# Loops written out: the turns of a two-layer graph kernel and the chunks of its recurrence

## The chip, the cores and the metric

The kernel runs on one core of one Trainium2 chip. The time is the device time of that core in microseconds; of several executions the median is given. All times of instructions below come from one profiled execution.

## The reference

32 graphs of 256 nodes with 128 features each (x is 32 x 256 x 128, adj is 32 x 256 x 256, int32) pass four layers, each fed with the layer norm of x and added to x: a graph convolution with mean messages, a slice attention with a two-way state-space mixer inside, a graph attention, and a gated recurrence over the 256 nodes. The last one sets half of this case:

```python
def step(carry, xs):
    h, c = carry
    xi_t, xf_t, xg_t, xo_t = xs
    i_t = jax.nn.sigmoid(xi_t + h @ V_i)
    g_t = jnp.tanh(xg_t + h @ V_c)
    o_t = jax.nn.sigmoid(xo_t + h @ V_o)
    c_new = h * c + i_t * g_t
    h_new = o_t * jnp.tanh(c_new)
    return ((h_new, c_new), h_new)
(_, _), hs = lax.scan(step, (h0, c0), (xi, xf, xg, xo))
```

Each of the 256 steps needs the h of the step before, for all 32 graphs at once.

## The kernel before, in words

The program has three blocks. In each, every engine runs its own instruction stream, and the streams meet at semaphores only. `prepare` loads and folds the weights. `graphs` (L450 on) runs the first three layers, two graphs (a pair) at a time, so NP = 16 pairs. `recurrence` (L1533 on) runs the last layer.

**Graphs.** The work on a pair is cut into five phases (gnn, slc, hyd with dt and gate, att), and these into stages. A table written out by hand, ORDER, gives for each engine the order of its stages within a turn; LAG gives how many turns a phase runs behind the first one, and a stage marked with + one more. `run` (L185) issues the stages of turn k for the pairs that exist; `turns` (L193) issues all turns. There k is a Python number in the first turns, then the register of a loop of the engine (`Fori`), then again a number. The loop begins at last + 1, where last is the largest lag of that engine: at turn 4 for TensorE, GpSimd and SyncE, at turn 5 for VectorE and ScalarE; it ends after turn 15. The same stage functions serve both forms. With a number, semaphore values and addresses are constants; with a register, they are worked out by register operations of the engine ahead of the instruction that uses them. From turn 16 on phases run dry.

**Recurrence.** 64 chunks of 4 steps. TensorE holds the hidden state's product with the three recurrent matrices: for each step nine matmuls with the high part of h (L1786), three with its low part (L1791), on top of the input's product that it made a chunk ahead (L1762). ScalarE makes the three gates from PSUM (L1706 factor, L1708 addend, L1710 o_gate), VectorE the new cell state by a scan (L1655), ScalarE its tanh (L1712), VectorE the product with o_gate as a 16-bit part (L1661 h_parts) and in full (L1662), the rest (L1664), and the product of h and cell for the next step (L1665). Between steps, TensorE runs three idle matmuls (L1770, `keep_running`), and the engines do the layer norm, the transposes and the output of other chunks. GpSimd raises to a power (L1733, rstd), SyncE loads chunks four ahead and stores finished ones.

Each engine runs chunks 0 to 3 with a Python number, chunks 4 to 59 as 14 turns of a loop of four chunks, and chunks 60 to 63 with a number again (`all_chunks`, L1571, and a copy of it for VectorE). `s[...].at(name, c)` gives a semaphore and the value that it has once the event `name` of chunk c has happened. Ahead of the scan stand two waits, L1649 or L1651 (the product L1665 of the step before, on VectorE itself) and L1653 with L1654 (the gate L1708 of ScalarE); ahead of h_parts stands one, L1660, and in step 0 of a chunk another, L1659:

```python
dve.wait_ge(*s["rec_act"].at(f"g{k}", c))
V.tensor_tensor_scan(out=cell[:].rearrange("p b e -> p (b e)"), data0=factor[:].rearrange("p b e -> p (b e)"),
...
if k == 0 and exists(c - 2):
    dve.wait_ge(*s["rec_out_pe"].at("rows", c - 2))
dve.wait_ge(*s["rec_act"].at(f"tanh_c{k}", c))
V.tensor_tensor(h_parts[:, 0, :], o_gate[:], tanh_c[:], ALU.mult).then_inc(*rec.give(f"h_high{k}"))
```

Of the kernel before, what the change touches and what calls it, by code (L numbers as in the profile page):

```python
# [33 lines left out]
NP = B // 2  # L34
# [11 lines left out]
CHUNKS = N // STEPS  # L46
# [137 lines left out]
def run(engine, stages, k):  # L184

    for phase, stage, late in ORDER[engine]:
        i = k - LAG[phase] - late
        if isinstance(k, int) and not 0 <= i < NP:
            continue
        stages[phase, stage](i)  # L190


def turns(eng, engine, stages):  # L193

    last = max(LAG[phase] + late for phase, _, late in ORDER[engine])
    for k in range(last + 1):
        run(engine, stages, k)
    with eng.Fori(last + 1, NP) as k:
        run(engine, stages, k)
    for k in range(NP, NP + last):  # L200
        run(engine, stages, k)


# [246 lines left out]
def graphs(nc, t_in, w, bank, X, x3_dram, decay_dram, first_x_loaded, x_loaded, large_loaded):  # L450

    with ExitStack() as ctx:
# [83 lines left out]
        with nc.Block() as block:  # L536
            @block.sync
            def _(sp):
# [23 lines left out]
                def load_decay(i):  # L562
# [3 lines left out]
                    for b in range(2):  # L566
# [3 lines left out]
                sp.wait_ge(cleared, CLEARED)  # L570
                sp.dma_start(decay_lines, dec[0:2 * NP, :]).then_inc(decay_cleared, 16)
                turns(sp, "sync", {("att", "stats"): load_att, ("gnn", "stats"): load_gnn, ("att", "add"): store,
                                   ("dt", "decay_out"): store_decay, ("dt", "decay_in"): load_decay})
                sp.wait_ge(x3_stored, 16 * 2 * NP)

            @block.vector
            def _(dve):
# [367 lines left out]
                def att_add(i):  # L945
                    dve.wait_ge(*att.at("elu", i))
                    V.scalar_tensor_tensor(out=x_of(i), in0=fin[:, 0, :], scalar=-1.0, in1=x_of(i), op0=ALU.add, op1=ALU.add
                                           ).then_inc(*att.give("x"))

                turns(dve, "vector", {  # L950
                    **{(p, "moments"): (lambda i, p=p: layer_moments(p, i)) for p in LAYER_NORMS},
                    **{(p, "var"): (lambda i, p=p: layer_var(p, i)) for p in LAYER_NORMS},
# [580 lines left out]
def recurrence(nc, w, bank, x3_dram, out):  # L1533
# [3 lines left out]
    Q = 4  # L1537
    C = STEPS * B
    with ExitStack() as ctx:
# [31 lines left out]
        def all_chunks(eng, chunk, before=None):  # L1571

            if before:
                before()
            for c in range(Q):
                chunk(c, c)
            with eng.Fori(1, CHUNKS // Q - 1) as turn:
                for q in range(Q):
                    chunk(turn * Q + q, q)
            for c in range(CHUNKS - Q, CHUNKS):  # L1580
                chunk(c, c % Q)

        def exists(c):
            return not isinstance(c, int) or 0 <= c < CHUNKS

        with nc.Block() as block:
            @block.sync
            def _(sp):
                def load(c, q):
                    if exists(c - Q):  # L1590
                        sp.wait_ge(*s["rec_out_dve"].at("sum", c - Q))
                    sp.dma_start(x_in[:, q, :], x3_tokens[bass.ds(c * C, C)]).then_inc(loaded[q], 16)

                def store(c, slot):
                    sp.wait_ge(*s["rec_out_dve"].at("sum", c))
                    sp.dma_start(out_tokens[bass.ds(c * STEPS, STEPS)], x_out[:, slot, :]
                                 ).then_inc(stored[slot], 16)

                def chunk(c, q):
                    if exists(c - 1):  # L1600
                        if exists(c + Q - 1):
                            load(c + Q - 1, (q - 1) % Q)
                        store(c - 1, (q - 1) % 2)

                def before():
                    for c in range(Q):
                        load(c, c)

                all_chunks(sp, chunk, before)
                store(CHUNKS - 1, (CHUNKS - 1) % 2)  # L1610
                for q in range(2):
                    sp.wait_ge(stored[q], 16 * CHUNKS // 2)

            @block.vector
            def _(dve):
                V = nc.vector
                rin, rec, rout = s["rec_in_dve"], s["rec_dve"], s["rec_out_dve"]

                def stats_of(c, q, turn):
                    dve.wait_ge(loaded[q], (turn + 1) * 16)  # L1620
                    V.bn_stats(stats[:, q, :], x_in[:, q, :]).then_inc(*rin.give("stats"))

                def var_of(c, q):
                    dve.wait_ge(*rin.at("stats", c))
                    dve.nop(nofuse=True)
                    V.bn_aggr(moments[:, q, :], stats[:, q, :]).then_inc(*rin.give("moments"))
                    dve.wait_ge(*rin.at("moments", c))
                    V.tensor_scalar(var[:, q:q + 1], moments[:, q, 1:2], LN_EPS, None, ALU.add).then_inc(*rin.give("var"))  # L1628

                def rows_of(c, q):  # L1630
                    dve.wait_ge(*s["rec_in_pool"].at("rstd", c))
                    if exists(c - 2):
                        dve.wait_ge(*s["rec_in_pe"].at("rowsT", c - 2))
                    V.tensor_scalar(rows[:, q % 2, 0:F - 1], x_in[:, q, 0:F - 1], moments[:, q, 0:1], rstd[:, q:q + 1],  # L1634
                                    ALU.subtract, ALU.mult).then_inc(*rin.give("rows"))

                def add_out(c, q):
                    dve.wait_ge(*s["rec_out_pe"].at("rows", c))
                    if exists(c - 2):

                        dve.wait_ge(stored[q % 2], stores_before(c, q))
                    V.tensor_tensor(x_out[:, q % 2, :], x_in[:, q, :], bank[7][:, 0:F], ALU.add).then_inc(*rout.give("sum"))

                def stores_before(c, q):
                    return (c // 2) * 16 if isinstance(c, int) else (c - q) * 8 + (q // 2) * 16

                def chunk(c, q, turn):
                    for k in range(STEPS):
                        h_now = hidden[:, q % 2, k, :]  # L1649
                        if k:  # L1650
                            dve.wait_ge(*rec.at(f"hc{k - 1}", c))  # L1651
                        elif exists(c - 1):
                            dve.wait_ge(*rec.at(f"hc{STEPS - 1}", c - 1))  # L1653
                        dve.wait_ge(*s["rec_act"].at(f"g{k}", c))  # L1654
                        V.tensor_tensor_scan(out=cell[:].rearrange("p b e -> p (b e)"), data0=factor[:].rearrange("p b e -> p (b e)"),  # L1655
                                             data1=addend[:].rearrange("p b e -> p (b e)"), initial=0.0, op0=ALU.mult, op1=ALU.add
                                             ).then_inc(*rec.give(f"c{k}"))
# [4 lines that stand above are left out]
                        V.tensor_tensor(h_now, o_gate[:], tanh_c[:], ALU.mult).then_inc(*rec.give(f"h{k}"))  # L1662
                        dve.wait_ge(*rec.at(f"h{k}", c))
                        V.tensor_tensor(h_parts[:, 1, :], h_now, h_parts[:, 0, :], ALU.subtract).then_inc(*rec.give(f"h_low{k}"))  # L1664
                        V.tensor_tensor(addend[:, :, 1], h_now, cell[:, :, 1], ALU.mult).then_inc(*rec.give(f"hc{k}"))  # L1665

                        ahead, slot = c + 2, (q + 2) % Q
                        if k == 0 and exists(c - 1):
                            add_out(c - 1, (q - 1) % Q)
                        if k == 1 and exists(ahead):  # L1670
                            stats_of(ahead, slot, turn + (q + 2) // Q)
                        if k == 2 and exists(ahead):
                            var_of(ahead, slot)
                        if k == 3 and exists(ahead):
                            rows_of(ahead, slot)

                dve.wait_ge(cleared, 5)
                for c in (0, 1):
                    stats_of(c, c, 0)
                    var_of(c, c)  # L1680
                    rows_of(c, c)
                for c in range(Q):
                    chunk(c, c, 0)
                with dve.Fori(1, CHUNKS // Q - 1) as turn:  # L1684
                    for q in range(Q):
                        chunk(turn * Q + q, q, turn)
                for c in range(CHUNKS - Q, CHUNKS):
                    chunk(c, c % Q, c // Q)
                add_out(CHUNKS - 1, (CHUNKS - 1) % Q)

# [162 lines left out]
```

## Time and profile before

| what | value |
|---|---|
| median of 3 runs | 1291.24 us (1288.67 to 1291.62) |
| the profiled execution, its own time | 1290.61 us |
| its span, first to last instruction | 1288.8 us |
| mean granted TensorE clock | 0.981 |
| busy: TensorE, VectorE, ScalarE, GpSimd | 1099.9, 946.7, 547.2, 335.5 us |
| data moved by DMA | 48.31 MB, mean 37 GB/s |
| instruction packets | 21 on queue 8, 21 on queue 14 |

The span is 1.8 us shorter than the execution's own time; what lies around it is not in the trace. The graphs' part ends near 836 us, and the recurrence fills the rest. TensorE's busy time counts pipelined matmuls, so it is not its rate. Register, branch and semaphore instructions are not in the busy times; they can be seen one line at a time, as those of an engine's sequencer (DVEq is VectorE's).

### The profile page before, as it was taken

The page shows a single profiled execution, that of the slowest core. Times are in us where ns is not written, and L with a number is a line of the kernel's source. Part 1 is how long each engine was busy: PE and PEld are TensorE (multiplying, and loading weights), DVE is VectorE, ACT ScalarE, POOL GpSimd, SP SyncE. Part 2 cuts the span into 40 slices and gives each one's busy share as a digit, 9 for nine tenths or more (in the row PEclk, how much of TensorE's full clock was granted, in tenths as well). Part 3 has the DMA queues.
Part 4 walks back from the last instruction along what each step waited for, and adds up shares of the span by engine and source line. Part 5 has one row for each costly group of instructions (what it writes and reads, how often), then busy time and mean ns, then how long its engine had stood idle before and what let it go on. Part 6 is the DMA issues. An engine that isn't in the chain of part 4 may idle for free. (4 is left out here: it accounts for less than half of the span.)

```text
span 1288.8 us, 33809 instructions
## 1 busy us (share of the span) xinstructions
PE 1099.9 (85%) x10145; PEld 839.4 (65%) x10145; DVE 946.7 (73%) x3723; ACT 547.2 (42%) x1883; POOL 335.5 (26%) x348
## 2 busy tenths in 40 slices
PE   5488999999999999999999997478888888788785
PEld 2367778778877878877887776345555555555553
DVE  1377988898898899889889865256666666666665
ACT  0134554554454455445445443233333333333333
POOL 1124434433433443443343332000000000000000
PEclk9999999999999999999999998689999999999998
DMA  8201021011101102101110101000000000000000
GB/s 252 83 17 51 18 59 41 17 58 43 46 26 58 41 17 58 41 21 53 57 42 18 43 26 42 9 21 18 20 20 17 20 20 18 18 20 19 18 20 14
DMA packets 55878, 48.31 MB, mean 37 GB/s; under 512 B 6391, under 2 KB 50683, under 8 KB 55836
## 3 DMA queue, kind: packets, MB, share of 16 engines
q1 hardware_dynamic: 49940, 39.64, 10.7%
q10 hardware_dynamic: 5896, 8.15, 2.0%
q8 instruction: 21, 0.34, 0.1%
q14 instruction: 21, 0.17, 0.0%
HBM read 39.12 MB, written 8.65 MB: 37 GB/s over the span
## 5 line engine op out<-in xcount | busy, mean ns | idle before, releaser
L1786 PEld LDWEIGHTS bank<-h_parts,v_rec 128*128 128x128 bf16 x2304 | 75.1, 96 | 177.7 <-DVE h_parts L1661 177.6
L1786 PE MATMUL bank<-h_parts,v_rec 128*128 128x32 f16 x2304 | 100.1, 178 | 89.5 <-DVE h_parts L1661 89.3
L1770 PE MATMUL bank<-v_rec 128*128 128x384 bf16 x759 | 165.5, 327 | 0.0
L1358 PE MATMUL bank<-statesT,w_in 128*128 128x128 f32 x1152 | 153.2, 278 | 4.7 <-ACT statesT L988 4.7
L1358 PEld LDWEIGHTS bank<-statesT,w_in 128*128 128x128 f32 x1152 | 142.0, 193 | 16.9 <-issue 9.5
L1733 POOL TENSOR_TENSOR rstd<-var,root 128x1 f32<-128x1 f32 x64 | 34.6, 540 | 398.1 <-DVE var L1628 398.1
L1706 ACT ACTIVATE factor<-bank 128x32 f32<-128x32 f32 x256 | 51.1, 200 | 203.5 <-PE bank L1791 203.5
L1655 DVE TENSOR_TENSOR_SCAN cell<-factor,addend 128x64 f32<-128x64 f32 x256 | 74.8, 292 | 73.8 <-ACT addend L1708 61.2
L1191 POOL TENSOR_TENSOR shares<-expo,ssum 128x512 f32<-128x512 f32 x64 | 71.9, 1125 | 190.3 <-DVE ssum L704 190.3
L1661 DVE TENSOR_TENSOR h_parts<-o_gate,tanh_c 128x32 f16<-128x32 f32 x256 | 49.2, 192 | 76.1 <-ACT tanh_c L1712 76.1
L1762 PE MATMUL bank<-rowsT,u_rec 128*128 128x128 f32 x384 | 91.4, 322 | 0.4 <-ACT rowsT L1700 0.4
L1712 ACT ACTIVATE tanh_c<-cell 128x32 f32<-128x32 f32 x256 | 58.8, 230 | 69.2 <-DVE cell L1655 69.2
L1770 PEld LDWEIGHTS bank<-v_rec 128*128 128x128 bf16 x759 | 70.0, 98 | 19.0 <-issue 0.3
L1320 PE MATMUL bank<-w_logits,rowsT_slc 128*128 128x512 f32 x128 | 67.1, 606 | 0.8 <-ACT rowsT_slc L988 0.7
L1329 PE MATMUL bank<-shares,rows_slc 128*128 128x512 f32 x128 | 61.9, 606 | 4.8 <-POOL shares L1191 4.8
L1017 ACT ACTIVATE expo<-expo 128x512 f32<-128x512 f32 x64 | 40.4, 631 | 53.6 <-DVE expo L687 53.6
L1463 PE MATMUL bank<-spread,sharesT 128*128 128x128 f32 x512 | 60.7, 277 | 1.4 <-ACT spread L1107 1.4
L1791 PE MATMUL bank<-h_parts,v_near 128*128 128x32 f16 x768 | 61.6, 181 | 0.0
L1440 PE MATMUL bank<-gated,w_out 128*128 128x128 f32 x512 | 59.9, 275 | 1.0 <-DVE gated L863 1.0
L1762 PEld LDWEIGHTS bank<-rowsT,u_rec 128*128 128x128 f32 x384 | 58.1, 192 | 3.5 <-ACT rowsT L1700 0.7
L1463 PEld LDWEIGHTS bank<-spread,sharesT 128*128 128x128 f32 x512 | 58.5, 192 | 1.7 <-ACT spread L1107 1.7
L1440 PEld LDWEIGHTS bank<-gated,w_out 128*128 128x128 f32 x512 | 58.5, 192 | 1.1 <-issue 1.1
(229 smaller groups left out, 2576.9 us busy)
## 6 DMA issues: line engine op xcount, KB each, us to landing
dec<-decay_scratch SPq DMA_DIRECT2D x32, 261.0 KB, 3.9
adj_a<-in_adj SPq DMA_DIRECT2D x16, 512.0 KB, 3.7
adj_t<-in_adj SPq DMA_DIRECT2D x16, 512.0 KB, 4.4
x_scratch<-X SPq DMA_DIRECT2D x32, 128.0 KB, 1.9
x_in<-x_scratch SPq DMA_DIRECT2D x64, 64.0 KB, 1.8
out<-x_out SPq DMA_DIRECT2D x64, 64.0 KB
w_in<-in_in_wT ACTq DMA_DIRECT2D x1, 2336.0 KB, 14.0
w_out<-in_hy_out_wT ACTq DMA_DIRECT2D x1, 1024.0 KB, 11.8
```

The source lines that it names most:

```text
L1191: Q.tensor_tensor(heads(shares[:, n, :]), heads(expo[:, n % 2, :]), broadcast(ssum[:, 1, n, :], 2, G), ALU.mult).then_inc(*s["slc_pool"].g ...
L1320: T.matmul(bank[3 - n % 2][:, :], rowsT["slc"][:, n * 128:(n + 1) * 128], pairs[:, :, ::-1] if n // 2 else pairs, start=True, stop=True).t ...
L1329: last = T.matmul(bank[3 - b][:, :], rows["slc"][:, 2 * b + k, :], shares[:, 2 * b + k, :], start=(k == 0), stop=(k == 1))
L1358: last = T.matmul(psum[:, (j % KT) * 128:(j % KT + 1) * 128], w["in"][:, k, j * 128:(j + 1) * 128], statesT[:, k, :], start=(k == 0), stop ...
L1440: last = T.matmul(bank[4][:, m * 128:(m + 1) * 128], w["out"][:, k, m * 128:(m + 1) * 128], gated[:, k, :], start=(k == 0), stop=(k == KT ...
L1463: last = T.matmul(bank[4][:, n * 128:(n + 1) * 128], sharesT[:, m, n * 128:(n + 1) * 128], spread[:, n // 2, m, :], start=(m == 0), stop=( ...
L1655: V.tensor_tensor_scan(out=cell[:].rearrange("p b e -> p (b e)"), data0=factor[:].rearrange("p b e -> p (b e)"), data1=addend[:].rearrange ...
L1712: S.activation(tanh_c[:], cell[:, :, 1], ACT.Tanh).then_inc(*rec.give(f"tanh_c{k}"))
L1762: last = T.matmul(gates[q % 2][g][:, 0:C], w["u"][:, g * F:(g + 1) * F], rowsT[:, q % 2, :], start=True, stop=False, skip_group_check=True)
L1770: T.matmul(bank[6][:, C:4 * C], w["v"][:, 0, 0:F], w["v"][:, n, :], start=True, stop=True)
L1786: T.matmul(gates[q % 2][g][:, k * B:(k + 1) * B], w["v"][:, share, g * F:(g + 1) * F], h_parts[:, 0, :], start=False, stop=True, skip_grou ...
L1791: T.matmul(gates[q % 2][g][:, k * B:(k + 1) * B], w["v_near"][:, g * F:(g + 1) * F], h_parts[:, 1, :], start=False, stop=True, skip_group_ ...
```

## The change

All loops of the engines go; every turn and every chunk is issued with a Python number. The stage functions, their order on each engine, the tiles and the sizes stay.

```diff
 def turns(eng, engine, stages):
 
     last = max(LAG[phase] + late for phase, _, late in ORDER[engine])
-    for k in range(last + 1):
-        run(engine, stages, k)
-    with eng.Fori(last + 1, NP) as k:
-        run(engine, stages, k)
-    for k in range(NP, NP + last):
+    for k in range(NP + last):
         run(engine, stages, k)
...
             if before:
                 before()
-            for c in range(Q):
-                chunk(c, c)
-            with eng.Fori(1, CHUNKS // Q - 1) as turn:
-                for q in range(Q):
-                    chunk(turn * Q + q, q)
-            for c in range(CHUNKS - Q, CHUNKS):
+            for c in range(CHUNKS):
                 chunk(c, c % Q)
...
                     stats_of(c, c, 0)
                     var_of(c, c)
                     rows_of(c, c)
-                for c in range(Q):
-                    chunk(c, c, 0)
-                with dve.Fori(1, CHUNKS // Q - 1) as turn:
-                    for q in range(Q):
-                        chunk(turn * Q + q, q, turn)
-                for c in range(CHUNKS - Q, CHUNKS):
+                for c in range(CHUNKS):
                     chunk(c, c % Q, c // Q)
                 add_out(CHUNKS - 1, (CHUNKS - 1) % Q)
```

## Rows read from the trace of the kernel before

**Rows 1.** The page's part 1: busy us, share of the span, instructions.

```profile
PE 1099.9 (85%) x10145; PEld 839.4 (65%) x10145; DVE 946.7 (73%) x3723; ACT 547.2 (42%) x1883; POOL 335.5 (26%) x348
```

**Rows 2.** Stretches of the recurrence: us from A to B, length, each engine's busy us.

```profile
core 0: us, PE busy (x) PEld busy (x) DVE busy (x) ACT busy (x) POOL busy (x), PEclk, DMA share, GB/s
843.80:847.60 3.80, 3.80 (x36) 2.52 (x34) 2.07 (x12) 1.52 (x10) 0.00 (x0) 0.51 0.00 0
872.40:1257.00 384.60, 309.42 (x3810) 199.08 (x3809) 248.14 (x1400) 148.22 (x954) 30.24 (x56) 1.00 0.07 19
1257.00:1281.00 24.00, 17.12 (x219) 10.94 (x217) 13.95 (x78) 8.53 (x57) 1.08 (x2) 1.00 0.05 13
```

**Rows 3.** The scan L1655: two stretches of the head, the loop, the tail.

```profile
L1655 DVE TENSOR_TENSOR_SCAN cell<-factor,addend x3: 291/292/293, 843.8 to 847.5; 128x64 f32<-128x64 f32 x3
...
L1655 DVE TENSOR_TENSOR_SCAN cell<-factor,addend x16: 291/292/293, 843.8 to 870.8; 128x64 f32<-128x64 f32 x16
...
L1655 DVE TENSOR_TENSOR_SCAN cell<-factor,addend x224: 291/292/293, 872.5 to 1255.3; 128x64 f32<-128x64 f32 x112
...
L1655 DVE TENSOR_TENSOR_SCAN cell<-factor,addend x16: 291/292/292, 1257.1 to 1284.1; 128x64 f32<-128x64 f32 x16
```

**Rows 4.** The timeline of step 0, in a looped and a straight chunk (start, us).

```profile
1188.17 0.20 ACT L1708 ACTIVATE addend<-bank 128x32 f32<-128x32 f32 x1
...
1188.40 0.29 DVE L1655 TENSOR_TENSOR_SCAN cell<-factor,addend 128x64 f32<-128x64 f32 x1 [0.25 <-ACT addend L1708]
...
1188.73 0.23 ACT L1712 ACTIVATE tanh_c<-cell 128x32 f32<-128x32 f32 x1 [0.26 <-DVE cell L1655]
...
1188.99 0.19 DVE L1661 TENSOR_TENSOR h_parts<-o_gate,tanh_c 128x32 f16<-128x32 f32 x1 [0.29 <-ACT tanh_c L1712]
...
1271.19 0.20 ACT L1708 ACTIVATE addend<-bank 128x32 f32<-128x32 f32 x1
...
1271.49 0.29 DVE L1655 TENSOR_TENSOR_SCAN cell<-factor,addend 128x64 f32<-128x64 f32 x1 [0.31 <-ACT o_gate L1710]
1271.81 0.23 ACT L1712 ACTIVATE tanh_c<-cell 128x32 f32<-128x32 f32 x1 [0.34 <-DVE cell L1655]
...
1272.14 0.19 DVE L1661 TENSOR_TENSOR h_parts<-o_gate,tanh_c 128x32 f16<-128x32 f32 x1 [0.36 <-ACT tanh_c L1712]
```

**Rows 5.** Lines L1654 and L1660 on VectorE's sequencer, 1229.6 to 1257 and to 1281.

```profile
L1654 DVEq ALU_OP  x12: 40/40/40, 1230.8 to 1255.0; - x12
...
L1654 DVEq EVENT_SEMAPHORE  x14: 21/21/21, 1257.0 to 1280.5; - x14
...
L1660 DVEq ALU_OP  x16: 40/40/40, 1229.6 to 1255.3; - x16
...
L1660 DVEq EVENT_SEMAPHORE  x4: 21/21/21, 1257.7 to 1279.3; - x4
```

**Rows 6.** Stretches from TensorE's first L1440 of turns 3, 4 and 10.

```profile
112.00:157.63 45.63, 44.20 (x359) 36.97 (x360) 38.06 (x125) 23.33 (x49) 18.90 (x17) 1.00 0.05 13
157.63:202.85 45.22, 44.07 (x361) 36.87 (x360) 40.34 (x131) 22.98 (x50) 18.17 (x17) 1.00 0.16 42
...
431.94:477.75 45.81, 44.20 (x362) 36.90 (x361) 41.16 (x132) 23.12 (x50) 18.53 (x17) 1.00 0.13 40
```

**Rows 7.** TensorE's idle time before L1494, in turn 4 and in turn 10.

```profile
  ACT vals L988: 2.0, 2
...
  ACT vals L988: 2.7, 2
```

**Rows 8.** DMA queues: 100 to 160 us, 250 to 700, 1257 to 1289 (packets, MB, share).

```profile
q8 instruction: 4, 0.07, 0.4%
...
q1 hardware_dynamic: 18080, 18.54, 14.0%
...
q8 instruction: 2, 0.03, 0.4%
```

## The prediction

> **What bounds the kernel now.** Three views, in this order. First the page's busy line: TensorE is busy 85% of the span [rows 1]. That average hides two stages, so I cut the span into stretches. In the graphs (to about 836 us) one turn is TensorE nearly without a gap: 44.20 of 45.81 us, VectorE 41.16 [rows 6]. In the recurrence nothing is full: TensorE 309 of 384.6 us, VectorE 248, ScalarE 148, at full clock [rows 2]. So the recurrence is bound by a chain of latencies: matmuls, gates on ScalarE, scan on VectorE, tanh on ScalarE, h_parts on VectorE, matmuls again. A delay in any handover of that chain is paid 256 times.
>
> Second, the same instruction in looped and in straight code. This kernel holds both forms already: chunks 0 to 3 and 60 to 63 are written out, 4 to 59 are looped. The scan L1655 runs once a step, so the distance of first and last start over the count less one is the step time. Looped: (1255.3 - 872.5) / 223 = 1.717 us. Straight tail: (1284.1 - 1257.1) / 15 = 1.80 us. Straight head: (870.8 - 843.8) / 15 = 1.80 us [rows 3]. The clock is 1.00 in the loop and in the tail up to 1281 us [rows 2], so it doesn't explain the difference. **Straight code is the slower one here, by 0.083 us a step.**
>
> Third, where in a step. Looped: the gate tanh L1708 ends at 1188.37 and the scan starts at 1188.40; tanh_c ends at 1188.96 and h_parts starts at 1188.99. Each handover takes 0.03 us. Straight, step 0 of a chunk: 1271.39 to 1271.49 and 1272.04 to 1272.14, 0.10 us each [rows 4]. The reader is to see that both handovers grew by 0.07 us and that each instruction kept its length. The scan has two waits: one for VectorE's own last product, long fulfilled, and one for ScalarE's gate, the late one (lines 1649 to 1654). An instruction carries one; the other stands ahead of it on VectorE's sequencer. Line 1654, the wait for the gate, is a separate EVENT_SEMAPHORE in the straight tail (x14), while the loop has a register operation of 40 ns there (x12, the rest fused) [rows 5]. So I read: in the loop the register operation takes the early wait and the scan itself carries the late one; in straight code the late wait stands alone, and the scan is dispatched only after it. L1660, the wait for tanh_c, has that form only four times in the tail, once per chunk [rows 5]: step 0 alone has a second wait there.
>
> **The change, part by part.**
>
> Recurrence. 56 chunks, 224 steps, go from looped to straight form. Each costs 1.80 - 1.717 = 0.083 us: 224 x 0.083 = +18.7 us. The pieces agree: 0.07 for every scan (224) and 0.07 for every fourth h_parts (56) make 0.07 x 280 = 19.6. The starts are rounded to 0.1 us, which over 15 intervals is 1.5 us on the sum: 17 to 20. Back edges and counters are in the 1.717 already, so nothing more is gained by removing them. Behind the waiting scan on VectorE stand h_parts, hidden and the two products; ScalarE's tanh and then TensorE's nine matmuls wait for them, so the delay moves the whole step.
>
> Removed register operations of the recurrence: nothing. Those of L1660 run while VectorE waits for tanh_c, which lasts 0.23 us on ScalarE [rows 4]; without that cover they would cost 0.04 us each. SyncE's and GpSimd's registers: nothing, since loads and rstd are issued two and more chunks ahead.
>
> Graphs. TensorE's, GpSimd's and SyncE's loops hold turns 4 to 15, VectorE's and ScalarE's 5 to 15. So turn 3 is straight everywhere, turn 4 is straight on VectorE and ScalarE, later ones are looped everywhere. On TensorE: turn 3 takes 45.63 us, turn 4 45.22, turn 10 45.81 [rows 6]. Here straight code is a little faster. One place to see it is L1494, which waits for ScalarE's values: 2.0 us of idle time in turn 4, 2.7 in turn 10 [rows 7]; VectorE and ScalarE, freed of address and wait registers, deliver earlier. An all-straight turn in full flow is in no row. Bounds: turn 3 says -0.18 (it is straight everywhere, but follows a turn without attention), turn 4 says -0.59 (TensorE looped). I take the middle, -0.4: turns 5 to 15 give 11 x -0.4 = -4.4, and turn 4, now straight on TensorE too, loses 0.2. Sum -4.2. Ends: 11 x -0.18 + 0.41 = -1.6, and 11 x -0.59 = -6.5; I allow 0 above, since late waits will stand alone in the graphs too.
>
> Instruction supply. The loops fetch nothing: 250 to 700 us shows data packets only. Straight stretches do: 4 packets on queue 8 in 60 us of the graphs, 2 in the 32 us of the tail [rows 8]. One packet takes 0.4% of 16 x 60 us over 4, about 1 us. Written out, some 890 us more of such stretches (turns 5 to 15, chunks 4 to 59) at one per 15 us make 59 more of them. Between nothing and 59 x 1 us I take nothing: turn 3 and the tail fetch at this pace, and their times, fetches included, are those used above. The cover is the run ahead of the fetch; without it the upper end would be paid.
>
> **Sum.** The profiled execution took 1290.61 us (span 1288.8). 1290.61 + 18.7 - 4.2 = 1305.1. The median of the runs, 1291.24, is 0.6 above it, so I forecast 1305.7 us, 1.1% slower. About 0.3% (4 us) is what can be told from no change.
>
> **The rivals.**
> 1. Faster: the slow steps belong to head and tail and not to straight code. In the middle the late wait would stay on the scan, the recurrence would cost nothing, and the graphs' 4.2 us be kept: 1287. It decides as soon as the recurrence costs under 4.2 / 224 = 0.019 us a step. For it: head and tail are also the places where less work is ahead. Against: chunks 60 and 61 have all their work ahead, L1654's form changes with the code, and the cost sits in two handovers. Chance 0.04.
> 2. Fetches show. Straight code on five engines must be supplied without a break, beside the adjacency loads. If a third of the 59 packets' 1 us were seen, +20 us: 1325. Against: turn 3 and the tail. Chance 0.06.
> 3. TensorE's clock falls. Slower steps leave it idle longer: busy 80% in the loop (309.42 / 384.60), 71% in the tail (17.12 / 24.00), both at 1.00, which is 2.4 GHz. Near 0.5, 1.2 GHz, in the first steps of the head, a step takes (847.5 - 843.8) / 2 = 1.85 [rows 2, 3], 0.05 more: 256 x 0.05 = +13, 1319. The graphs are far busier and safe. Chance 0.03.
> 4. The graphs gain more than their rows say and leave less than 4 us: they would have to gain 1.3 us a turn, 14.7 / 11. Chance 0.03, at about 1294.
> 5. Faster: the back edges hide a stall. If the engine on the path waited for one packet, 1 us [rows 8], at each of the 11 graph and 14 recurrence back edges, writing them out would give 25 us back: 1305.7 - 25 = 1281. Against: no instruction packet moves in ten looped turns [rows 8], and the looped times contain the back edges. Chance 0.01. This is where the Trainium skill (Runtime: NRT & Kernel Launch, Instruction fetch mechanics) speaks for the change: it says that a taken branch out of the buffered window forces a fetch, one reason why kernels prefer full unrolling. The trace shows no such fetch.
>
> **How the numbers follow.** The forecast has 0.83. Its own bounds: 1291.2 + 17 - 6.5 = 1301.7 and 1291.2 + 20 - 0 = 1311.2. The range, 1301 to 1312, takes these in and the start of rival 2. Faster 0.05 (rivals 1 and 5), same 0.03 (rival 4), slower 0.92.
>
> **What the changed profile would show.** Right: scans L1655 1.80 us apart in all chunks, L1654 as EVENT_SEMAPHORE 256 times less a few, the two handovers at 0.10 us in the middle, turns of 45.2 to 45.6 us on TensorE, instruction packets at a steady pace to the end, and no idle time that ends by "issue" at their places. Wrong: scans 1.72 us apart in the middle (rival 1), single steps or turns 1 us longer than their neighbours (rival 2), a granted clock near 0.5 after 850 us (rival 3), turns under 45 us (rival 4).

## The result and the profile after

The changed kernel takes 1308.31 us (median of 4 runs, 1306.09 to 1312.12) against 1291.43 us (4 runs, 1288.67 to 1293.33) of the kernel before: ratio 1.0135, 95% interval 1.0105 to 1.0166, so 16.9 us more. The profiled execution took 1312.12 us, the longest of the four. Its page:

```profile
span 1310.3 us, 28670 instructions
...
PE 1098.5 (84%) x10145; PEld 840.1 (64%) x10145; DVE 936.7 (71%) x3723; ACT 543.3 (41%) x1883; POOL 334.5 (26%) x348
...
q8 instruction: 81, 1.33, 0.4%
q14 instruction: 61, 0.50, 0.1%
```

The counts of real instructions are those of before [rows 1]. In all there are 5,139 fewer: 6,171 register and branch instructions went, and 1,032 separate waits came. VectorE, ScalarE, TensorE and GpSimd are each busy a little less. Yet the span is 21.5 us longer. Averages don't say where, stretches do. Turn 4 on TensorE, turns 5 to 15, and chunks 4 to 59:

```profile
core 0: us, PE busy (x) PEld busy (x) DVE busy (x) ACT busy (x) POOL busy (x), PEclk, DMA share, GB/s
162.99:208.45 45.46, 44.08 (x362) 36.90 (x361) 40.36 (x131) 23.14 (x50) 18.41 (x17) 1.00 0.15 42
208.45:708.12 499.67, 484.88 (x3952) 405.82 (x3950) 443.47 (x1441) 254.45 (x540) 202.53 (x177) 1.00 0.15 42
874.72:1278.60 403.88, 303.21 (x3810) 195.08 (x3809) 248.07 (x1400) 144.29 (x952) 30.34 (x56) 1.00 0.07 20
```

A turn in full flow is 499.67 / 11 = 45.42 us, 0.39 less than turn 10 of before [rows 6]. The mean hides one odd turn. Ten of the eleven take 45.45 to 45.49 us, and turn 11 takes 45.09; before, all eleven take 45.81 to 45.83. Turn 11 here:

```profile
481.21:526.30 45.09, 44.08 (x362) 36.89 (x361) 39.71 (x131) 23.13 (x50) 18.53 (x17) 1.00 0.15 43
```

So a steady turn gains 0.37; what is odd about turn 11 stands in the last section.

The recurrence's middle is 19.3 us longer than its 384.6 [rows 2], at the same clock. VectorE is busy 248 us in both: nothing was computed more slowly, the chain had more gaps. Line numbers of the recurrence are 9 to 14 smaller now; the scan is L1646:

```profile
L1646 DVE TENSOR_TENSOR_SCAN cell<-factor,addend x224: 291/292/293, 874.7 to 1276.8; 128x64 f32<-128x64 f32 x112
its engine sat idle before it (us, times) until:
  ACT o_gate L1696: 75.4, 222
```

(1276.8 - 874.7) / 223 = 1.803 us a step, the form of head and tail [rows 3] in every chunk. Two steps in the middle, from the timeline (the first h_parts is that of step 0, the rest is step 1):

```profile
1192.18 0.23 ACT L1698 ACTIVATE tanh_c<-cell 128x32 f32<-128x32 f32 x1 [0.34 <-DVE cell L1646]
1192.52 0.19 DVE L1652 TENSOR_TENSOR h_parts<-o_gate,tanh_c 128x32 f16<-128x32 f32 x1 [0.36 <-ACT tanh_c L1698]
...
1193.41 0.20 ACT L1694 ACTIVATE addend<-bank 128x32 f32<-128x32 f32 x1
...
1193.71 0.29 DVE L1646 TENSOR_TENSOR_SCAN cell<-factor,addend 128x64 f32<-128x64 f32 x1 [0.38 <-ACT o_gate L1696]
...
1194.04 0.23 ACT L1698 ACTIVATE tanh_c<-cell 128x32 f32<-128x32 f32 x1 [0.34 <-DVE cell L1646]
1194.30 0.19 DVE L1652 TENSOR_TENSOR h_parts<-o_gate,tanh_c 128x32 f16<-128x32 f32 x1 [0.30 <-ACT tanh_c L1698]
```

The slow handovers of [rows 4] are there: 0.10 us from the gate's end to the scan, 0.11 from tanh_c to h_parts in step 0, and 0.03 from tanh_c to h_parts in step 1, where h_parts has one wait only. The releaser that the view names for the scan, o_gate, is the trap: the scan waits for addend, and o_gate is merely what ended last before it started. VectorE's sequencer shows what stands ahead of the two:

```profile
L1645 DVEq EVENT_SEMAPHORE  x226: 21/21/21, 871.1 to 1276.8; - x113
...
L1651 DVEq EVENT_SEMAPHORE  x56: 21/21/21, 875.3 to 1272.0; - x56
```

The records of the trace, though not these views, also name the semaphore of each wait. In all 224 steps of chunks 4 to 59 of the changed kernel the instruction at L1645 waits for ScalarE's semaphore, and the scan itself for VectorE's own. In the loop of the kernel before it is the reverse: the register operation at L1654 waits for VectorE's own semaphore, and the scan for ScalarE's. So that step of the prediction, a reading there, is seen directly.

**The 5 us ahead of all this.** Turn 3 starts at 117.4 us here and at 112.0 before, though the code up to there is the same. TensorE's clock fell for longer in this execution:

```profile
84.00:92.00 8.00, 7.76 (x40) 7.79 (x41) 6.08 (x33) 1.80 (x5) 2.42 (x3) 0.57 0.00 0
...
112.00:117.37 5.37, 4.43 (x43) 2.70 (x41) 3.33 (x8) 1.12 (x3) 0.43 (x1) 0.68 0.00 0
```

and the kernel before, in the stretch that answers to the first:

```profile
82.00:90.00 8.00, 7.53 (x52) 7.24 (x53) 6.52 (x36) 2.47 (x6) 2.00 (x2) 0.79 0.00 0
```

In the eleven profiled experiments below turn 3 starts between 110.8 and 114.1 us; all but one, which changes the order of some waits, have the same code up to there. Three of them (1, 2 and 4) have the graphs straight exactly as here and start it at 111.5, 113.3 and 113.8 us. So the 5 us are scatter of single executions and no part of the change, though this execution lies outside what the others show; it makes up much of the 3.8 us by which the profiled run lies above the median.

### The profile page after: what moved, and what is told of

Read it like the earlier page. It is cut to its first block and busy times, and to the rows that moved or that the text cites. A ratio compares the mean times of both kernels' runs of the same rounds, so it can differ in the third digit from the quotient of the medians.

```text
span 1310.3 us, 28670 instructions
## 1 busy us (share of the span) xinstructions
PE 1098.5 (84%) x10145; PEld 840.1 (64%) x10145; DVE 936.7 (71%) x3723; ACT 543.3 (41%) x1883; POOL 334.5 (26%) x348
## 5 line engine op out<-in xcount | busy, mean ns | idle before, releaser
L1719 POOL TENSOR_TENSOR rstd<-var,root 128x1 f32<-128x1 f32 x64 | 34.7, 542 | 417.4 <-DVE var L1619 417.4
L1646 DVE TENSOR_TENSOR_SCAN cell<-factor,addend 128x64 f32<-128x64 f32 x256 | 74.6, 292 | 89.2 <-ACT o_gate L1696 87.5
## 6 DMA issues: line engine op xcount, KB each, us to landing
w_out<-in_hy_out_wT ACTq DMA_DIRECT2D x1, 1024.0 KB, 12.2
```

## The experiments

Theory A: the cost is the late wait standing alone on VectorE's sequencer. Theory B, the main rival: straight code is slow because it must be fetched. Each kernel was timed in turn with the kernel before on the same chip.

**1. The late wait rides.** The changed kernel, two pairs of waits written in the other order.

```diff
+dve.wait_ge(*s["rec_act"].at(f"g{k}", c))
 if k:
     dve.wait_ge(*rec.at(f"hc{k - 1}", c))
 elif exists(c - 1):
     dve.wait_ge(*rec.at(f"hc{STEPS - 1}", c - 1))
-dve.wait_ge(*s["rec_act"].at(f"g{k}", c))
...
+dve.wait_ge(*s["rec_act"].at(f"tanh_c{k}", c))
 if k == 0 and exists(c - 2):
     dve.wait_ge(*s["rec_out_pe"].at("rows", c - 2))
-dve.wait_ge(*s["rec_act"].at(f"tanh_c{k}", c))
```

> All straight as in the changed kernel, but ahead of the scan and of h_parts VectorE's late wait (for ScalarE) is written first and the early one second, so that the late one rides on the instruction. Theory A (the late wait standing alone costs 0.07 us a handover): steps 1.71 us, the recurrence back at about 385 us for chunks 4 to 59, graphs unchanged at 45.45 us a turn: about 1287 us, 4 us under the kernel before. Theory B (straight code is slow because its instructions must be fetched): steps stay 1.78 to 1.85 us, time about 1308 us.

Measured: 1283.67 us against 1292.61 of the kernel before, ratio 0.9929 (0.9915 to 0.9942). Its scans in chunks 4 to 59, and a step 0:

```profile
L1646 DVE TENSOR_TENSOR_SCAN cell<-factor,addend x224: 291/292/293, 866.7 to 1248.6; 128x64 f32<-128x64 f32 x112
its engine sat idle before it (us, times) until:
  ACT addend L1694: 59.5, 222
```

```profile
1200.40 0.20 ACT L1694 ACTIVATE addend<-bank 128x32 f32<-128x32 f32 x1
1200.63 0.29 DVE L1646 TENSOR_TENSOR_SCAN cell<-factor,addend 128x64 f32<-128x64 f32 x1 [0.24 <-ACT addend L1694]
1200.96 0.23 ACT L1698 ACTIVATE tanh_c<-cell 128x32 f32<-128x32 f32 x1 [0.27 <-DVE cell L1646]
1201.22 0.19 DVE L1652 TENSOR_TENSOR h_parts<-o_gate,tanh_c 128x32 f16<-128x32 f32 x1 [0.30 <-ACT tanh_c L1698]
```

381.9 / 223 = 1.713 us a step, both handovers 0.03 us. There are as many separate waits as in the changed kernel, but now they are the early ones, done long before the instruction that needs them (L1643 and L1645 ahead of the scan, for VectorE's own last product):

```profile
L1643 DVEq EVENT_SEMAPHORE  x177: 21/21/21, 873.1 to 1273.8; - x177
```

```profile
L1645 DVEq EVENT_SEMAPHORE  x59: 21/21/21, 871.4 to 1268.7; - x59
```

The code is as straight as in the changed kernel and fetches as much (81 and 61 instruction packets). Theory B falls. It gained more than forecast: the eight chunks that had always been straight became faster too (7.20 to 6.90 us in the head, 7.21 to 6.86 in the tail, 2.6 us in all), which I had left out.

**2 and 3. Each half alone.** The change of `turns` only, and the change of the two chunk loops only (VectorE's copy of the loop changes as the one shown). Both edits are against the kernel before.

```diff
-    for k in range(last + 1):
-        run(engine, stages, k)
-    with eng.Fori(last + 1, NP) as k:
-        run(engine, stages, k)
-    for k in range(NP, NP + last):
+    for k in range(NP + last):
         run(engine, stages, k)
```

> Only the graphs' turns written out, the recurrence looped. Theory A: turns 4 to 15 at 45.45 us in place of 45.81, steps of the loop 1.717: 4 us less than the kernel before, 1287 us. Theory B: fetches beside the adjacency loads show in the graphs, no gain or a loss.

Measured: 1289.70 us, ratio 0.9977 (0.9965 to 0.9989), 2.9 us less. Turns 5 to 15, 499.66 / 11 = 45.42 us each:

```profile
204.40:704.06 499.66, 484.87 (x3952) 405.82 (x3950) 443.43 (x1441) 254.62 (x540) 202.54 (x177) 1.00 0.15 42
```

```diff
-            for c in range(Q):
-                chunk(c, c)
-            with eng.Fori(1, CHUNKS // Q - 1) as turn:
-                for q in range(Q):
-                    chunk(turn * Q + q, q)
-            for c in range(CHUNKS - Q, CHUNKS):
+            for c in range(CHUNKS):
                 chunk(c, c % Q)
```

> Only the recurrence's chunks written out, the graphs looped. Both theories: about 19.4 us more than the kernel before, 1311 us; chunks 4 to 59 at 7.200 us. Together with the run that has only the graphs straight it says whether the two parts add up to the measured +16.9 us.

Measured: 1312.22 us, ratio 1.0154 (1.0138 to 1.0169), 19.6 us more. Both halves together: 19.6 - 2.9 = 16.7, and the whole change measured 16.9. They add up.

**4. One more late wait alone.** The changed kernel, in steps 1 to 3 with a wait that is fulfilled anyway, put first so that tanh_c's wait stands alone.

```diff
+if k:
+    dve.wait_ge(*s["rec_act"].at(f"o{k}", c))
 dve.wait_ge(*s["rec_act"].at(f"tanh_c{k}", c))
```

> The changed kernel with one more wait ahead of h_parts in steps 1 to 3 (for the gate o, fulfilled long before), written first, so that the wait for tanh_c stands alone in these steps too. Theory A: 192 more handovers at 0.07 us, +13.4 us on the changed kernel: all four steps of a chunk at 1.85 us, about 1322 us. Theory B: one more short instruction per step changes the fetch by 192 of some 6000 instructions on VectorE, under 1 us: 1309 us.

Measured: 1321.66 us, ratio 1.0224 (1.0208 to 1.0240): 29.1 us over the kernel before, 12.2 over the change. The scans:

```profile
L1646 DVE TENSOR_TENSOR_SCAN cell<-factor,addend x225: 291/291/293, 872.1 to 1289.5; 128x64 f32<-128x64 f32 x113
```

417.4 / 224 = 1.863 us a step, 0.06 more: three handovers to h_parts in four got dearer. In chunks 4 to 59, 448 slow handovers in place of 280 (1.6 times) cost 0.146 us a step over the loop's 1.717 in place of 0.086 (1.7 times). The loss grows with the number of late waits that stand alone, close to in proportion.

**5. The same swap in the looped kernel.** The kernel before with the diff of experiment 1.

> The kernel before, looped, with the same swap of VectorE's two waits ahead of the scan and of h_parts. Theory A: in the loop the wait that the register operation takes and the one that rides may change places, then the looped steps become slow, 1.78 us and more, +15 to +20 us; if the looped form keeps the late wait on the scan whatever the order, chunks 4 to 59 stay at 6.87 us and only the 8 straight chunks gain 0.33 us each, -2.7 us. Theory B: the order of two waits does nothing: 1291 us.

Measured: 1308.08 us, ratio 1.013 (1.0105 to 1.0155), as slow as the change, without a further turn or chunk written out. Chunks 4 to 59 and the tail:

```profile
L1655 DVE TENSOR_TENSOR_SCAN cell<-factor,addend x224: 290/292/294, 874.3 to 1276.2; 128x64 f32<-128x64 f32 x112
its engine sat idle before it (us, times) until:
  ACT o_gate L1710: 74.7, 209
...
L1655 DVE TENSOR_TENSOR_SCAN cell<-factor,addend x15: 291/292/293, 1277.9 to 1301.9; 128x64 f32<-128x64 f32 x15
its engine sat idle before it (us, times) until:
  ACT addend L1708: 5.3, 15
```

Looped 401.9 / 223 = 1.802, straight 24.0 / 14 = 1.714: the step times of the kernel before [rows 3] turned round. So the form of the code by itself isn't what costs; the two forms place two waits differently.

The place is the scan alone. There the register operation of 40 ns now carries the late wait in the loop, and the handover takes 0.12 us in the middle steps, 0.02 more than with a separate wait in straight code:

```profile
1200.28 0.19 ACT L1708 ACTIVATE addend<-bank 128x32 f32<-128x32 f32 x1
...
1200.59 0.29 DVE L1655 TENSOR_TENSOR_SCAN cell<-factor,addend 128x64 f32<-128x64 f32 x1 [0.39 <-ACT o_gate L1710]
```

The handover from tanh_c to h_parts, turned round in step 0 by the same edit, stays at 0.03 us. What stands ahead of h_parts in step 0 of the loop:

```profile
L1660 DVEq EVENT_SEMAPHORE  x56: 21/21/21, 879.8 to 1276.2; - x56
```

L1660 is the early wait, for rows; the late one rides although it is written first. So the rule has two halves of unequal strength. In straight code the wait written first rides and the later one stands alone, at both places of VectorE and at the two of TensorE shown below. In a loop it is the other way round at the scan, in both orders, but at h_parts the late wait rides in both orders. A reading that fits all of it: where the value of the later wait needs a register operation of its own, that operation takes the wait written ahead of it; where none lies between the two, the order is as in straight code. No run tests this reading. The source was written in the order that suits the loop.

**6. Only VectorE looped.** The chunks straight on all other engines, the graphs looped as before. The recurrence's edit, against the changed kernel:

```diff
             for c in range(CHUNKS):
                 chunk(c, c % Q)
...
-                for c in range(CHUNKS):
-                    chunk(c, c % Q, c // Q)
+                for c in range(Q):
+                    chunk(c, c, 0)
+                with dve.Fori(1, CHUNKS // Q - 1) as turn:
+                    for q in range(Q):
+                        chunk(turn * Q + q, q, turn)
+                for c in range(CHUNKS - Q, CHUNKS):
+                    chunk(c, c % Q, c // Q)
```

> Recurrence straight on TensorE, ScalarE, GpSimd and SyncE, looped on VectorE alone; graphs looped. Theory A (the cost sits on VectorE's waits): chunks 4 to 59 at 6.87 us, 1291 us, as the kernel before. Theory B (supply of straight code, above all TensorE's, the longest stream): slow as the changed kernel, 1305 us or more.

Measured: 1291.53 us, ratio 1.0001 (0.9987 to 1.0015). The scan's step time (L1650 there):

```profile
L1650 DVE TENSOR_TENSOR_SCAN cell<-factor,addend x225: 290/292/293, 875.0 to 1259.1; 128x64 f32<-128x64 f32 x113
```

384.1 / 224 = 1.715 us. TensorE's straight stream, the longest one, costs nothing in the recurrence; the whole loss is VectorE's.

**7 to 9. The graphs by engine.** In the kernel before, `turns` writes out the engines named; the others and the recurrence stay looped.

```diff
     last = max(LAG[phase] + late for phase, _, late in ORDER[engine])
+    if engine in ("vector", "scalar"):
+        for k in range(NP + last):
+            run(engine, stages, k)
+        return
     for k in range(last + 1):
```

> Kernel before, with the graphs' turns straight on VectorE and ScalarE alone. If turn 4 of the kernel before (45.22 us) shows their share: turns 5 to 15 at 45.2 to 45.45 us, 4 to 6.5 us less than the kernel before: 1285 to 1287 us.

Measured: 1285.41 us, ratio 0.9943 (0.9918 to 0.9968). Turns 5 to 15 are 497.65 / 11 = 45.24 us each:

```profile
204.95:702.60 497.65, 484.80 (x3951) 405.59 (x3950) 444.94 (x1442) 254.67 (x540) 200.79 (x177) 1.00 0.14 41
```

With `("tensor", "gpsimd", "sync")` in its place:

> Kernel before, with the graphs' turns straight on TensorE, GpSimd and SyncE alone. If the gain is VectorE's and ScalarE's: turns stay at 45.8 us or become slower by up to 0.2 us, 1291 to 1294 us. If TensorE's register operations were what was saved: turns at 45.4 us, 1287 us.

Measured: 1293.33 us, ratio 1.001 (0.9996 to 1.0024). Its turns are 46.05 us:

```profile
202.21:708.71 506.50, 486.10 (x3952) 405.82 (x3950) 452.67 (x1441) 254.25 (x540) 205.90 (x177) 1.00 0.14 41
```

With `("tensor",)`:

> Kernel before, with the graphs' turns straight on TensorE alone. TensorE, GpSimd and SyncE straight together made a turn 46.05 us against 45.81 looped. Theory A for the graphs (a late wait of TensorE stands alone there, 51 ns an instruction, at a few places of a turn): turns at 46.05 us with TensorE alone. Rival: the cost is GpSimd's or SyncE's; then turns stay at 45.8 us.

Measured: 1291.54 us, ratio 1.0003 (0.9989 to 1.0016), turns of 45.99 us:

```profile
201.76:707.61 505.85, 486.11 (x3952) 405.81 (x3951) 451.93 (x1441) 254.50 (x540) 204.73 (x177) 1.00 0.14 41
```

Against 504.00 / 11 = 45.82 looped: VectorE and ScalarE straight give 0.58 us a turn back, TensorE straight takes 0.17, GpSimd and SyncE 0.06 more; together -0.35, and the mean turn of all straight is 0.40 less. Turn 11 makes the difference: it is 45.57 us in experiment 7 and 45.09 in the changed kernel. In the other ten turns the parts add up: 45.21, 45.98 and 46.05 against 45.82 make -0.61, +0.17 and +0.06, together -0.38, and the changed kernel has 45.45, 0.37 less. TensorE's part has a place. On its sequencer, in turn 10 of the kernel that has TensorE straight (line numbers are 4 larger there than before), the wait for statesT (L1382) and that for mixed0 (L1304) stand alone:

```profile
L1382 PEldq EVENT_SEMAPHORE  x1: 51/51/51, 445.5 to 445.5; - x1
```

```profile
L1304 PEldq EVENT_SEMAPHORE  x1: 51/51/51, 473.9 to 473.9; - x1
```

In the kernel before, a register operation stands at the first place, done at 443.3 us, 2 us ahead of the load of weights that needs it:

```profile
L1378 PEldq ALU_OP  x1: 32/32/32, 443.3 to 443.3; - x1
```

**10. TensorE's late waits too.** All loops written out, the diff of experiment 1, and the waits turned round at five places of TensorE, four of them shown (the fifth, for spread0 ahead of the projection of x, is turned as that for spread1).

```diff
-pe.wait_ge(*s["gnn_act"].at("hidden1", i))
 if c:
     pe.wait_ge(*s["gnn_dve"].at("mixed0", i))
+pe.wait_ge(*s["gnn_act"].at("hidden1", i))
...
+pe.wait_ge(*s["slc_act"].at("statesT", i))
 if started(i - 1):
     pe.wait_ge(*s["hyd_act"].at("spread1", i - 1))
-pe.wait_ge(*s["slc_act"].at("statesT", i))
...
-pe.wait_ge(*s["hyd_act"].at("xT", i))
-pe.wait_ge(*s["gate_dve"].at("z_gate", i))
 pe.wait_ge(*s["hyd_dve"].at("mix", i))
+pe.wait_ge(*s["gate_dve"].at("z_gate", i))
+pe.wait_ge(*s["hyd_act"].at("xT", i))
...
+pe.wait_ge(*s["att_act"].at(f"values{b}", i))
 pe.wait_ge(*s["att_act"].at("bilinear", i))
-pe.wait_ge(*s["att_act"].at(f"values{b}", i))
```

> All loops written out, VectorE's late waits first as in the run where the late wait rides, and in the graphs TensorE's late waits first as well, ahead of L1358 (statesT), L1303 (mixed0), L1494 (vals) and L1423 (mix). Theory A: the 0.24 us that the straight form of TensorE, GpSimd and SyncE costs a turn goes mostly: turns at 45.21 to 45.27 us in place of 45.45, 2 to 3 us less than that run, about 1281 us. Rival: the 0.05 us steps belong to instruction supply of TensorE's stream; then turns stay at 45.45 us and the time at 1283.7 us.

Measured: 1280.75 us, ratio 0.9919 (0.9906 to 0.9933). Its turns are 497.66 / 11 = 45.24 us:

```profile
204.31:701.97 497.66, 484.83 (x3952) 405.63 (x3951) 444.86 (x1442) 254.68 (x540) 202.28 (x177) 1.00 0.15 42
```

Turn 11 is 44.85 us, the other ten are 45.28 or 45.29, against 45.45 in experiment 1. So 0.17 of the 0.23 us that TensorE, GpSimd and SyncE straight cost came back, as much as TensorE's part. Which of the five places gave it, no run separates. The medians alone would not show it: the interval of the ratio overlaps that of experiment 1.

**11. The cheap half of each.** The recurrence of experiment 1, and in the graphs only VectorE and ScalarE straight; against the kernel before, `turns` changes so:

```diff
 def turns(eng, engine, stages):
...
+    if engine in ("vector", "scalar"):
+        for k in range(NP + last):
+            run(engine, stages, k)
+        return
```

> Recurrence straight with VectorE's late waits written first, and in the graphs only VectorE and ScalarE straight (TensorE, GpSimd and SyncE looped). If the parts add up: turns at 45.21 us, 0.24 us under the all-straight graphs, 11 or 12 times: 2.7 us less than the run with the late wait riding and straight graphs (1283.7 us), so about 1281 us, the fastest of all.

Measured: 1280.87 us, ratio 0.9917 (0.9899 to 0.9935), with the step time of experiment 1. The two ways end at the same time, some 27 us under the change and 10.4 under the kernel before; the all-straight one is the simpler program.

## Why the prediction was right, and where it was off

- The reading of head and tail held to 0.003 us: 1.80 forecast for a straight step, 1.803 measured. Rivals 1, 3 and 5 are out: the middle pays as the tail does; the recurrence's clock is 1.00 from 850 to 1303 us (its first steps, 845.9 to 849.6 us, ran at 0.55, as those of before did at 0.51); and writing out the recurrence's loops gave nothing back beyond 0.004 us a step (1.717 to 1.713 in experiment 1). Rival 4 is out too: the graphs gained 4.1 us in the profile.
- The recurrence's term was 18.7 and measured 19.3 in the profile. 0.7 of it is something else: two of its steps, at 956 and 1236 us, are 0.35 us longer (below). That is rival 2 in a small way.
- The supply of instructions was forecast at 59 more packets on queue 8 and no time. There are 60 more (81 against 21), and in the recurrence all the time that fetches are seen to cost is those 0.7 us. In the graphs they are seen in turn 11 alone (below).
- The mechanism, argued before from a few handovers, is now shown: it goes away when the order of the waits is turned (experiment 1), comes without further straight code (5), grows when one more wait is made to stand alone (4), and sits on VectorE (6).
- What I had wrong in that reading is its generality. I wrote that in straight code the late wait stands alone. It is the later written one; here that happened to be the late one. What I read of the loop, that the register operation takes the early wait, is right too, but by the order in the source and not because the wait is early: in experiment 5 the same operation ahead of the scan takes the late one.
- The graphs' term: the middle of two bounds, -0.4 a turn, came out at -0.40, and turn 4 lost 0.24, not 0.2. The middle was a choice without a reason, and that it hit so closely is luck: a steady turn gained 0.37, the odd turn 11 brought the rest, and the -0.37 is a gain of 0.61 less a loss of 0.23 that the bounds did not separate. The engines named for the gain (VectorE and ScalarE) were the right ones; which of their instructions brought it, no run separates. That TensorE would lose by the same mechanism was only allowed for in the bound of 0 and cost 0.17.
- The sum of the profile's pieces is 19.3 - 4.1 = +15.2; the medians say +16.9, their interval 13.6 to 21.4. The remaining 1.7 us lie within that interval and are not assigned. The forecast of +14.5 was short by these and by the 0.6 us of the recurrence's term.

## What to carry to other kernels

Where an instruction has two waits, only one rides on it: see in the trace which one stands alone, and make that the one that has long been fulfilled. On a latency chain the late wait standing alone costs 0.07 us each time (0.09 on a register operation); the early one standing alone costs nothing that shows (236 such waits ahead of the scan in experiment 1, at 1.713 us a step). The order in the source that is right in a loop can be wrong in straight code, as at this scan, but need not be, as at h_parts: read the place off the trace. If a kernel has its first and last turns written out, they are a free measurement of what the whole would do, before anything is built.

## What the hardware showed that was not expected

Straight code is not supplied quite for free, but nearly. In 250 to 700 us of the changed kernel instruction packets move all the time, where the loops moved none [rows 8]:

```profile
q8 instruction: 29, 0.48, 0.4%
q14 instruction: 22, 0.18, 0.1%
```

They show at three places, each time as one instruction of VectorE that starts 0.35 us too late. In the graphs it is in turn 11, where the mask of the graph attention (L889) starts 0.44 us after the separate wait ahead of it; in turns 4 to 10 and 12 to 15 it starts 0.08 us after it:

```profile
501.22 0.69 DVE L889 TENSOR_SCALAR mask<-adj_t 128x1024 f32<-128x1024 int32 x1 [0.28 <-issue]
```

In experiment 7 the same mask is late in the same turn, by 0.34 us, and the turn is 0.36 us longer. In the changed kernel the turn comes out 0.36 us shorter all the same: behind the mask, bT (L813) takes 0.28 us where it takes 0.92 in turn 10. Why, was not traced. In the recurrence two handovers are late: that to the scan of step 1 of chunk 15, and that to h_parts of step 0 of chunk 54. At 955.67 addend is ready, the separate wait L1645 starts at 955.7 and takes 21 ns, and the scan starts only at 956.11, 0.35 us later than its neighbours do. The second is the same with tanh_c and L1651:

```profile
955.47 0.20 ACT L1694 ACTIVATE addend<-bank 128x32 f32<-128x32 f32 x1
...
956.11 0.29 DVE L1646 TENSOR_TENSOR_SCAN cell<-factor,addend 128x64 f32<-128x64 f32 x1 [0.72 <-ACT o_gate L1696]
...
1236.07 0.19 DVE L1652 TENSOR_TENSOR h_parts<-o_gate,tanh_c 128x32 f16<-128x32 f32 x1 [0.72 <-ACT tanh_c L1698]
```

Between 955.0 and 957.6 us one packet of instructions moves on queue 14. The run with only the recurrence straight is late at the same two places; with one more wait standing alone nine steps are over 1.9 us, two of them by such a gap ahead of a scan. In six others it is an instruction right behind h_parts, whose late wait had stood alone: four times `hidden`, which waits for nothing (0.28 to 0.30 us late), twice the one after it (0.10 to 0.11). The ninth step is only 0.05 us longer than usual. The late `hidden` of one such step (in the step before it starts 0.11 us after h_parts):

```profile
973.31 0.19 DVE L1654 TENSOR_TENSOR h_parts<-o_gate,tanh_c 128x32 f16<-128x32 f32 x1 [0.37 <-ACT tanh_c L1700]
973.70 0.19 DVE L1655 TENSOR_TENSOR hidden<-o_gate,tanh_c 128x32 f32<-128x32 f32 x1 [0.20 <-issue]
```

In the three kernels where no late wait of VectorE stands alone in the recurrence, none of 256 steps is over 1.9 us. I read it as the change to the next block of instructions falling right behind a wait that stands alone, where nothing covers it. Counting VectorE's instructions in the trace, its sequencer's included, bears this out. The three late ones of the changed kernel are numbers 1,599, 3,135 and 4,415, multiples of 128 apart; all late places of VectorE named here, in the other kernels too, have the same remainder by 128 (63, counted from 0), and queue 14 moves code in packets of 8,192 bytes. Sixteen such borders lie in the changed kernel's recurrence, and the two that show are the two that fall between a late wait and its instruction. In experiment 1 the same two borders fall between an early wait and its instruction, and nothing is late. No run moved a border on purpose. The Trainium skill (Runtime: NRT & Kernel Launch, Instruction fetch mechanics) says that the cost of crossing a block is mostly hidden. The trace agrees for all but the crossings named here.
